# Attention stacks built through memory, for all heads at once, in a vision tower on eight cores

**Profile.** One profiled execution on the slowest core, in us unless ns is written; L12 is line 12 of the kernel. 1 busy time (PEld: TensorE's weight loads), 2 busy tenths in 40 slices (PEclk: granted clock), 3 DMA queues, 4 the chain that ended last, 5 costly groups with the idle time before them and its releaser, 6 DMA issues.

```text
span 500.5 us, 9555 instructions; the slowest of 8 cores (490.7 to 500.5 us)
## 1 busy us (share of the span) xinstructions
PE 442.3 (88%) x2898; PEld 291.9 (58%) x2898; DVE 327.9 (66%) x713; ACT 292.5 (58%) x698; POOL 135.1 (27%) x252
## 2 busy tenths in 40 slices
PE   8999896998869999899999999999998854769993
PEld 5999785885434445445454454454554421768992
DVE  3698766977668687686777776886893322334451
ACT  4345231123538767778877698777678751435661
POOL 2003040215216112334103243122121051053453
PEclk9999997999999999999999999999999985589997
DMA  8953303312001333001334002359000026133110
GB/s 228 311 193 122 108 1 70 73 37 61 0 1 37 68 73 130 2 2 38 73 68 129 1 2 56 74 154 238 2 1 1 1 61 154 34 72 98 37 32 25
DMA packets 22995, 35.92 MB, mean 72 GB/s; under 512 B 6107, under 2 KB 17276, under 8 KB 22882
## 3 DMA queue, kind: packets, MB, share of 16 engines
q1 hardware_dynamic: 21538, 32.23, 25.0%
q0 software_dynamic: 1408, 3.09, 2.2%
HBM read 23.36 MB, written 6.30 MB: 59 GB/s over the span
## 4 chain that ended last, share of the span: by engine, by line
PE 36%; ACT 6%; issue 6%; DVE 5%; DMA 2%; another core or an unknown queue 1%; POOL 1%; ACTq 0%; DVEq 0%; POOLq 0%
PE ring L696 20%; PE O L696 8%; PE CV L696 7%; ACT P L1081 4%; DMA out<-y_rows,tile_rows 2%; DVE rm L1332 2%; DVE tok_rows L1374 1%; DVE sums L1346 1%; PE CV L877 1%; ACT P L1113 0%; ACT qk L1050 0%; ACT sq L1036 0%; ACT sums L1093 0%; DVE y_rows L1479 0%
## 5 line engine op out<-in xcount | busy, mean ns | idle before, releaser
L1332 DVE TENSOR_REDUCE rm<-ring 120x1 f32<-120x360 f32 x384 | 183.5, 526 | 50.4 <-PE ring L696 46.4
L1081 ACT ACTIVATE P<-ring 120x360 f32<-120x360 f32 x384 | 152.3, 474 | 45.8 <-PE ring L696 45.0
L696 PE MATMUL ring<-big 128*120 128x360 bf16 (+1 forms) x384 | 101.0, 330 | 10.0 <-DMA big<-parts 4.4
L696 PE MATMUL ring<-stack_second 96*120 96x360 bf16 (+1 forms) x384 | 97.8, 329 | 3.8 <-ACT P L1081 2.2
L696 PEld LDWEIGHTS ring<-big 128*120 128x120 bf16 (+1 forms) x384 | 48.7, 133 | 50.6 <-issue 25.4
L696 PEld LDWEIGHTS ring<-stack_second 96*120 96x120 bf16 (+1 forms) x384 | 47.7, 132 | 50.3 <-issue 32.1
L1631 POOL CAST rmp<-rm 120x6 bf16<-120x6 f32 x96 | 22.5, 235 | 137.7 <-DVE rm L1341 111.6
L1113 ACT ACTIVATE P<-ring,b 128x120 f32<-128x120 f32 x104 | 29.1, 367 | 23.1 <-PE ring L696 19.5
L696 PE MATMUL O<-P,v_second 120*32 120x360 f32 x384 | 39.0, 478 | 2.9 <-ACT P L1081 2.9
L1731 POOL DMA_INDIRECT out<-y_rows,tile_rows x26 | 25.8, 993 | 50.6 <-DVE y_rows L1482 38.4
L696 PE MATMUL O<-P,v_first 120*32 120x360 f32 x384 | 39.0, 478 | 0.2 <-ACT P L1081 0.2
(11 more groups left out here) (158 smaller groups left out, 587.9 us busy)
## 6 DMA issues: line engine op xcount, KB each, us to landing
raw<-x SPq DMA_DIRECT2D x12, 570.0 KB, 5.2
big<-parts SPq DMA_DIRECT2D x96, 45.0 KB, 2.1
stack_second<-parts SPq DMA_DIRECT2D x96, 45.0 KB, 2.1
w<-c_w SPq DMA_DIRECT2D x16, 256.0 KB, 3.7
big<-w_conv SPq DMA_DIRECT2D x6, 448.0 KB, 10.5
tile_rows<-sorted_rows SPq DMA_DIRECT2D x5, 483.8 KB, 7.2
sorted_rows<-c_empty SPq DMA_DIRECT2D x1, 1935.0 KB, 12.2
sorted_rows<-c_empty SPq DMA_DIRECT2D x1, 1209.4 KB, 16.5
```

Source lines behind the costliest of these rows:

```text
L696: return nc.tensor.matmul(out_ap, lhsT, rhs, start=start, stop=stop, skip_group_check=True, **kw)
L1081: nc.scalar.activation(P[n % NP][:, j % 2, :], half(use)[0:KB, :], ACT.Exp, scale=SCALE).then_inc(read[slot(use)], 1)
L1332: nc.vector.tensor_reduce(rm[u % 2][:, n // 2, n % 2:n % 2 + 1], half(use)[0:KB, :], AX.X, ALU.max).then_inc(read[slot(use)], 1)
```

**Old kernel.**

- time, median of 3 runs: 502.15 us (501.91 to 511.38)
- the profiled execution, time and span: 502.55 us, span 500.5 us
- spans of the cores: 490.7 to 500.5 us
- TensorE busy: 442.3 us (88%)
- VectorE busy: 327.9 us (66%)
- ScalarE busy: 292.5 us (58%)
- GpSimd busy: 135.1 us (27%)
- DMA, stack<-parts: 192 transfers of 45 KB, 2.1 us to landing

**Computes.**

```python
h = conv7x7_stride3(x, L0_tok_W) + L0_tok_b              # 16 x 720 tokens x 128
h = h + attn(layernorm(h))                                # 8 heads of 16, rope on q and k, softmax, out_w
h = h + ffn(layernorm(h))
# ffn: q,k,v = x@Wq+bq, ...; o = softmax(q k^T / 4) v @ Wo + bo
#      t = layernorm(x + o) * g + b
#      idx = argmax(softmax(t @ gate_W + gate_b))         # one of 8 experts a token
#      out = (gelu(t @ W1[idx] + b1[idx]) @ W2[idx] + b2[idx]) * max prob
```

**Change tried.** The three parts are stored to memory, one transfer each (128 partitions, q and k), and twelve transfers of 16 rows bring them to the stack, each for all heads. One semaphore counts the twelve. The parts' buffers are waited for by the stores and no longer by the transfers to the stack. The chains' places are set anew: those of the first by tap, those of the second by step, and the first maxima start at tap 40 of the second image and take 34 taps, in place of tap 28 and 44. The diff is cut; left out are the new semaphores and the order of a few row splits on ScalarE and VectorE.

```diff
-STACK_IN = 16 * len(TERMS)
+STACK_IN = 16 * 2 * len(TERMS)
-FIRST_AT = {"mean.0": 3, "mean.1": 3, "var.0": 7, "var.1": 9, "q.0": 12, "qp.0": 12, "k.0": 13, "kp.0": 14,
-            "q.1": 16, "qp.1": 17, "k.1": 18, "kp.1": 19, "v.0": 21, "v.1": 23}
-CONSTS_AT = IMAGE_TAPS + 2
-MAX0_AT, MAX0_TAPS, MAX0_FIRST = IMAGE_TAPS + 28, 44, 36
+FIRST_AT = {"mean.0": 5, "mean.1": 5, "var.0": 9, "var.1": 11, "q.0": 14, "qp.0": 14, "k.0": 15, "kp.0": 16,
+            "q.1": 18, "qp.1": 19, "k.1": 20, "kp.1": 21, "v.0": 23, "v.1": 24}
+CONSTS_AT = IMAGE_TAPS + 4
+MAX0_AT, MAX0_TAPS, MAX0_FIRST = IMAGE_TAPS + 40, 34, 36
...
 PE_AT = (
-    {"mean.0": (0, 0), "mean.1": (1, 0), "var.0": (2, 0), "var.1": (2, 1), "q.0": (3, 1), "qp.0": (4, 0),
-     "k.0": (4, 1), "kp.0": (5, 0), "v.0": (5, 0), "q.1": (5, 1), "qp.1": (5, 1), "k.1": (5, 1), "kp.1": (6, 0),
-     "v.1": (6, 0)},
+    {"mean.0": (0, 0), "mean.1": (0, 1), "var.0": (1, 0), "var.1": (1, 1), "q.0": (3, 0), "qp.0": (3, 1),
+     "k.0": (4, 0), "kp.0": (4, 1), "q.1": (5, 0), "qp.1": (5, 1), "k.1": (6, 0), "kp.1": (6, 1), "v.0": (7, 0),
+     "v.1": (7, 1)},
...
 ACT_AT = (
-    {"inverse.0": (2, 1), "inverse.1": (3, 1), "high.0": (5, 0), "middle.0": (5, 1), "high.1": (6, 0),
-     "middle.1": (7, 0)},
+    {"inverse.0": (1, 1), "inverse.1": (2, 0), "high.0": (5, 0), "middle.0": (5, 1), "high.1": (7, 0),
+     "middle.1": (7, 1)},
...
+        SAVED = nc.dram_tensor("saved_parts", [2 * B, C, 6, L], BF16)
+
         def stack_heads(sp, i, a):
             c = chain_no(i, a)
-            sp.wait_ge(mid_ready, 2 * (c + 1))
-            for h in range(H):
-                for r, (qp, kp) in enumerate(TERMS):
-                    if h == 0 and r == FIRST_LOW:
-                        sp.wait_ge(low_ready, 2 * (c + 1))
-                    sp.dma_start(stack[i][HD * r:HD * (r + 1), :, h, :],
-                                 parts[HD * h:HD * (h + 1), qp:4 + kp:3 + kp - qp, :]).then_inc(stacked[h], 16)
+            by_head = SAVED[c, :, :, :].rearrange("(h p) z n -> p z h n", p=HD)
+
+            def save(n, ready):
+                sp.wait_ge(ready, 2 * (c + 1))
+                sp.dma_start(SAVED[c, :, n:n + 4:3, :], parts[:, n:n + 4:3, :]).then_inc(part_saved[n], 16)
+
+            def spread(*places):
+                for r, z in places:
+                    n = TERMS[r][z]
+                    sp.wait_ge(part_saved[n], 16 * (c + 1))
+                    sp.dma_start(stack[i][HD * r:HD * (r + 1), z, :, :], by_head[:, 3 * z + n, :, :]).then_inc(stacked, 16)
+
+            save(0, high_ready)
+            spread((0, 0), (0, 1))
+            save(1, mid_ready)
+            spread((1, 0), (4, 0), (2, 1), (5, 1))
+            save(2, low_ready)
+            spread((2, 0), (3, 0), (1, 1), (3, 1), (5, 0), (4, 1))
...
-                if n % (2 * HB) == 0:
-                    pe.wait_ge(stacked[h], (chain_no(i, a) + 1) * STACK_IN)
+                if n == 0:
+                    pe.wait_ge(stacked, (chain_no(i, a) + 1) * STACK_IN)
...
-                for h in range(H) if hf == 0 else ():
-                    act.wait_ge(stacked[h], c * STACK_IN)
+                if c and hf == 0:
+                    act.wait_ge(part_saved[0], 16 * c)
```

More of the change, by code:

```diff
@@ L307 @@
 POOL_AT = (
-    {"normalise.0": (0, 1), "normalise.1": (2, 1), "rest.0": (5, 0), "low.0": (6, 0), "rest.1": (5, 0),
-     "low.1": (6, 0)},
+    {"normalise.0": (1, 0), "normalise.1": (2, 0), "rest.0": (5, 0), "low.0": (5, 1), "rest.1": (7, 0),
+     "low.1": (7, 1)},
     {"normalise.0": (-2, 0), "rest.0": (3, 0), "low.0": (3, 1), "normalise.1": (3, 0), "rest.1": (6, 0),
@@ L587, in build @@
         ones_ready = sem("ones_ready")
-        stacked = [sem(f"stacked{h}") for h in range(H)]
+        part_saved = [sem(f"part_saved{n}") for n in range(3)]
+        stacked = sem("stacked")
         maxima_ready, rowmax_part, minus_ready = sem("maxima_ready"), sem("rowmax_part"), sem("minus_ready")
@@ L1065, in middle @@
                 act.wait_ge(rest_ready, 2 * chain_no(i, a) + hf + 1)
+                if chain_no(i, a) and hf == 0:
+                    act.wait_ge(part_saved[1], 16 * chain_no(i, a))
                 nc.scalar.activation(part_of(1, hf), qk[:, :, cols(hf)], ACT.Copy).then_inc(mid_ready, 1)
@@ L1141, in _ @@
             high_rows(NK + 3)
[L1142 to L1145, removed]
+            high(0, 0, 0)
+            middle(0, 0, 0)
+            high(0, 0, 1)
+            high_rows(NK + 4)
+            middle(0, 0, 1)
+            for k in range(NK + 5, 2 * NK - 1):
                 high_rows(k)
+            high_rows(2 * NK - 1)
             shared_sum(1)
@@ L1529, in _ @@
             combine(15)
+            low_rows(14)
+            combine(16)
             for n in range(MAX0_FIRST):
                 reduce_rows(0, n)
[L1532 to L1535, removed]
+                if n == 5:
                     low_rows(15)
                     combine(17)
+                elif n == 11:
+                    low_rows(16)
                 elif n == 18:
-                    low_rows(16)
-                elif n == 24:
                     low_rows(17)
-                elif n == 29:
+                elif n == 26:
                     fold(1)
@@ L1653, in low @@
                 hold(pool)
+                if chain_no(i, a) and hf == 0:
+                    pool.wait_ge(part_saved[2], 16 * chain_no(i, a))
+                    hold(pool)
                 nc.gpsimd.tensor_tensor(part_of(2, hf), qk[:, :, cols(hf)], part_of(1, hf), ALU.subtract).then_inc(low_ready, 1)
```

**Forecast.** The prediction took TensorE to be bound by its own work except where it waits for the stack. 502 + 7 (first stretch) + 10 (three later waits) - 5 (new places) = 514 us, range 494 to 528.

**Effect.** Change in run time: +9.5%.

The kernel with the change takes 552.14 us (551.67 to 553.28, median of 4 runs) against 502.51 us before in the same series: 1.095 times, 95% interval 1.081 to 1.109, slower. A fifth run, not in that median, took 545.09 us. The profiled execution took 551.87 us, its slowest core spans 550.0 us. Some runs of every kernel here take a few per cent longer, with the cores of one die at a lower granted clock; such runs are left out of the ratios, and of the times of before that stand beside an experiment.

A forecast was written before the change was run, and what follows sets the result against it.

The forecast's parts named there:

- The first product waits for all twelve spreads, complete at about 95 us: At the first stack, the first maxima product needs all twelve transfers, which follow three stores; stack complete at about 95 us.
- 19 us or likelier 24 us: Time from the high parts to the complete stack: 19 us if stores and transfers overlap well, 24 us likelier.
- The two later stores: Stores of middle and low parts, queued behind earlier transfers to the stack: forecast at 4.8 and 5.3 us.
- A wait of 11 to 14 us in place of 4.4: TensorE's wait at the first maxima product of the first stack, forecast at 11 to 14 us instead of 4.4.
- The 81 us: Time at which TensorE was to reach the first maxima product, its place moved back by eleven taps: about 81 us.
- Net loss about 7 us: Loss forecast for the first stack's wait, of which the rest of the stretch hides a little: about 7 us.
- The three later chains wait 2 to 7 us each, together about 10 us: Waits for the three later stacks at their first maxima products: 2 to 7 us each, together about 10 us.
- The time from the high parts to the product: In the three later chains, six steps of about 2.9 us up to the first maxima product: some 16 to 17 us.
- the optimistic end for the transfers: The lower estimate from the high parts to the complete stack, if stores and transfers overlap well: 19 us.
- Nothing hides these waits: In the three later chains the waits are lost in full, as TensorE is busy 76.5 of 80 us there.
- The new places give 4 to 5 us: Spreading the second chain's projections over the steps, where TensorE idles 4.1 of 13 us, wins back about 4 to 5 us.
- The sum, 514 us: Whole kernel: 502 + 7 + 10 - 5 = 514 us, with chance 0.53 of slower by over 2%.

**Why the prediction was wrong.**

The main cause of the loss of 50 us: the first score product of each unit's row maxima now waits until the whole stack of eight heads is there, 24.3 to 25.5 us after the high parts are ready and their store is issued, where it had waited for one head of it, 5.5 us after the first transfer was issued. Of TensorE's time on the slowest core 48.9 us go into four such waits, against 4.4 us in the first of them before. With that wait alone made to cover all heads in the kernel before, it took 601.75 us in place of 502.79 to 504.75 us; with the waits of the kernel after split by halves of the heads, it took 509.54 us in place of 552.14 us.

- "The first product waits for all twelve spreads, complete at about 95 us": right. It started at 96.27 us, 25.1 us after the first store, forecast as 19 us or likelier 24 us from 72.3 us on (which makes 96.3 us, not 95). The terms inside were not right: the stores landed in 2.8 us when nothing was ahead of them, not 4.2 us, and the twelve transfers to the stack were the slow part, 21 us of the whole when two of the three stores were left out (23.8 us in all). The two later stores, priced at 4.8 and 5.3 us in this chain, cost 0.8 to 2.1 us a stack together. The sum held by luck, because two errors met.
- "A wait of 11 to 14 us in place of 4.4": 16.8 us. TensorE came at 79.5 us, not 81 us, and the stack was complete 1 us later. The 81 us had been reckoned with eleven taps and should have been 82 us or more: the first maxima moved by twelve, from tap 28 to 40. "Net loss about 7 us" in this stretch was too small: the wait alone grew by 12.4 us, and against the kernel with the new places alone the first product came 14.2 us later on the same core.
- "The three later chains wait 2 to 7 us each, together about 10 us": this is the step that failed. They waited 9.7, 12.0 and 10.5 us, together 32 us. The mechanism was right, its size was off for two reasons. The time from the high parts to the product was taken as 16 to 17 us, and is 13.5 to 15.0 us. And the sum used the optimistic end for the transfers: with its own likelier 24 us and 16.5 us it would have said 22 us, still 10 us short.
- "Nothing hides these waits": right. Up to a late point of the attention steps the slowest core lost 48.4 us beside the kernel with the new places alone, and its waits for the stacks are 47.9 us longer. The granted clock falls in each wait (0.50 from 84 to 94 us; the first product behind it takes 0.55 us, with the new places alone 0.36 us). This the forecast did not price. From the first stack's first product on, 2.3 to 6.7 us a core were lost beyond the waits. The slow clock is a likely cause (on the slowest core it was still 0.50 from 184 to 188 us, behind the second wait), but no run separates it from others.
- "The new places give 4 to 5 us": right, as far as it can be told. With the places alone and the transfers of before, the kernel took 495.26 us against 502.79 to 504.75 us, 0.9828 times (0.9787 to 0.9868). These 8 to 9 us hold more than the second chain's steps: the early wait falls from 4.4 to 0.7 us too, and the clock stays at 1.00 behind it.
- The sum, 514 us with a range to 528 us, missed 552.14 us by 38 us: about 22 us in the three later waits, about 5 us in the first (12.4 us more waiting for a net 7), about 7 us in the tail, which remain unexplained (they lie in waits of ScalarE and others that the profile puts down to another core or an unknown queue, and between the cores the tail differs by -1.5 to 7.6 us from that with the new places alone), and the rest, some 3 us, beyond the waits and in small differences.

The 48 direct transfers were not slow where it mattered. They needed 33 to 35 us for a whole stack, some 8 to 10 us more than the way through memory, but in the order in which TensorE uses the heads, so that this time ran beside the products. The change made the whole sooner and its first part later.

**What to carry to other kernels.**

Ask of a batch of transfers when its first part can be used, not when the last has landed: fewer, larger transfers under one semaphore may finish sooner and still cost the reader the whole transfer time. A wait that a change adds in one of several like stages is to be worked out for each of them, from the trace's own gap between producer and reader, and with one and the same estimate of the transfer. And look at the target of a transfer as well as at its bytes: here transfers of 180 KB that write 16 partitions moved 107 GB/s, and transfers of 135 KB that write 96 moved 186 GB/s.

**What the runs showed of the hardware that was not expected.**

- Transfers from memory to 16 partitions ran at about 107 GB/s when they followed one another (twelve of 180 KB in 20.8 us), with the DMA engines shown as busy nearly all the time (0.95). As many bytes, as rows of the same 1440 bytes, to 96 partitions a transfer (sixteen of 135 KB) took 11.9 us, 186 GB/s, at a share of 0.74. That brought a kernel that stores only the high parts and fills the whole stack from them from 544.20 us to 507.15 us (508.05 us the median of three runs). The Trainium skill, Advanced Engine Details and Errata, section DMA Bandwidth Details, says that the state buffer has 16 ports of 27.2 GB/s, each for 8 partitions of its own. By that figure the 107 GB/s measured are the rate of about four ports, an estimate. No run here shows the ports themselves, nor whether the new order of the source rows had a part in the gain.
- Two of three stores of 360 KB beside those narrow transfers cost 0.8 to 2.1 us a stack (25.1 us against 23.8 us at the first), though they are a fifth of the bytes.
- The share of the DMA engines is no measure of what they move: 1.12 stood for 125 GB/s and 0.69 for 199 GB/s in two kernels that moved the same amount of data to the same places.
